# Two row tiles in one 16-bit element of the edge transposes, and codes made by a compare and a 32-bit shift-or

### What does this kernel compute?

```python
e = leaky_relu(feat_1 + feat_2.T, 0.2)          # 4096 x 4096, rank-one sums
att = where(adj > 0, e, NEG_INF)
U = softmax(att, axis=1)
prop_u = U @ x                                  # first propagation
rowsum = sum(U * 0.5 * U, axis=1)
...                                             # feat from x, prop_u, rowsum
pu = U @ feat                                   # second propagation
...                                             # out, then the expert layer on x + out
```

### Which lines change?

The 0/1 signs become bytes. Two row tiles (r = 0, 1) share one 16-bit element, so that a pair of column tiles takes four transposes instead of eight. VectorE makes the compare with the threshold row apart from the transposes, as bytes in a buffer of two slots (two instructions a pair, `levels`), and one instruction a pair over 2 x 128 32-bit words shifts the transposed signs left by one and ors them with the compare. The codes (0, 1, 2, 3) are as before, but the bytes of a 512-row stretch lie in the order (h, i, r) instead of (r, h, i), so both kinds of masks, in both propagations, read them with a step of two bytes and write in the old order. ScalarE's sign instruction of a chunk becomes two (two row tiles and one).

```diff
@@ -108,7 +108,11 @@
         meanvar = pro[:, 1536:1600].rearrange("p (t c) -> p t c", c=2)
 
         adjc = stage[:].rearrange("p (c t w) -> p c t w", c=2, t=SB)
-        natb = nat[:].bitcast(BF16).rearrange("p (c t w) -> p c t w", c=2, t=SB)
+        bits = nat[:, 0:1024].bitcast(U8).rearrange("p (c h w r) -> p c r h w", c=2, h=2, r=2)
+        twins = nat[:, 0:1024].bitcast(BF16).rearrange("p (c h w) -> p c h w", c=2, h=2)
+        level = nat[:, 1024:1536].bitcast(U8).rearrange("p (k q w) -> p k q w", k=2, q=2)
+        levels32 = nat[:, 1024:1536].bitcast(U32).rearrange("p (k q w) -> p k q w", k=2, q=2)
+        edges32 = edges[:].bitcast(U32).rearrange("p (j w) -> p j w", j=T)
         feats = stage[:].rearrange("p (t d) -> p t d", d=F)
         w1 = stage[:, 0:2048].bitcast(F16).rearrange("p (k e h) -> p k e h", k=2, e=E)
         w2s = stage[:, 2048:4096].rearrange("p (e k d) -> p e k d", e=E, k=HH)
@@ -154,7 +158,7 @@
         factors_ready, parts_ready, squares_ready = sem("factors_ready"), sem("parts_ready"), sem("squares_ready")
         diag_ready, colmean_done, quarter_done = sem("diag_ready"), sem("colmean_done"), sem("quarter_done")
         thr_out, thr_in, thr_free = sem("thr_out"), sem("thr_in"), sem("thr_free")
-        v_done = sem("v_done")
+        v_done, level_done = sem("v_done"), sem("level_done")
         gt_done, gt2_done, tp_done, code_done = sem("gt_done"), sem("gt2_done"), sem("tp_done"), sem("code_done")
         pos_ready, neg_ready, ring_free = sem("pos_ready"), sem("neg_ready"), sem("ring_free")
         evac_done, acc_free = sem("evac_done"), sem("acc_free")
@@ -181,6 +185,12 @@
         RING = 4
         PAIRS = T // 2
         BP = JB // 2
+
+        def by_pair(ap):
+            return ap.rearrange("p (h i r) -> p r h i", h=2, r=2)
+
+        def by_tile(ap):
+            return ap.rearrange("p (r h i) -> p r h i", r=2, h=2)
 
         FG = (0, JB, T - SB, T)
         QUARTERS = ((0, 0), (0, 1), (1, 0), (1, 1))
@@ -448,7 +458,8 @@
             def edge_signs(c, landed):
 
                 act.wait_ge(adj_in[c], landed)
-                nc.scalar.activation(natb[:, c, 0:SB - 1], adjc[:, c, 0:SB - 1], ACT.Sign).then_inc(gt_done, 1)
+                nc.scalar.activation(bits[:, c, 0], adjc[:, c, 0:2], ACT.Sign)
+                nc.scalar.activation(bits[:, c, 1, 0], adjc[:, c, 2], ACT.Sign).then_inc(gt_done, 1)
 
             def positive_masks(s, jt, pair, p, coded=False):
 
@@ -456,8 +467,8 @@
                     if not coded:
                         act.wait_ge(code_done, pair * 2 + (q + 1))
                     act.wait_ge(ring_free, pair * 2 + (q + 1))
-                    nc.scalar.activation(ring[:, 0, (2 * p + q) % 4, :],
-                                               edges[:, ds((jt + q) * N + s * W, W)], ACT.Relu,
+                    nc.scalar.activation(by_tile(ring[:, 0, (2 * p + q) % 4, :]),
+                                               by_pair(edges[:, ds((jt + q) * N + s * W, W)]), ACT.Relu,
                                                bias=kpow[:, 1, ds(jt + q, 1)], scale=kpow[:, 0, ds(jt + q, 1)]
                                          ).then_inc(pos_ready, 1)
 
@@ -599,7 +610,7 @@
             def edge_signs(c, landed):
 
                 dve.wait_ge(adj_in[c], landed)
-                nc.vector.tensor_scalar(natb[:, c, SB - 1], adjc[:, c, SB - 1], 0.0, None,
+                nc.vector.tensor_scalar(bits[:, c, 1, 1], adjc[:, c, SB - 1], 0.0, None,
                                         ALU.is_gt).then_inc(gt2_done, 1)
 
             edge_signs(0, 16)
@@ -661,16 +672,23 @@
                                                          hi[:, g, jt + t], ALU.mult, ALU.subtract)
                 return ins
 
+            def levels(s, b, p):
+
+                if not (isinstance(s, int) and isinstance(b, int)) or (s * B + b) * BP + p > 1:
+                    dve.wait_ge(code_done, (s * B + b) * (2 * BP) + (2 * p - 2))
+                for q in range(2):
+                    ins = nc.vector.tensor_scalar(level[:, p % 2, q], thr[:, 1, :],
+                                                  f2[:, ds(b * JB + (2 * p + q), 1)], None, ALU.is_lt)
+                ins.then_inc(level_done, 1)
+
             def codes(s, b, n, p):
 
-
                 dve.wait_ge(tp_done, n * BP + (p + 1))
-                for q in (2 * p, 2 * p + 1):
-                    jt = b * JB + q
-                    nc.vector.scalar_tensor_tensor(
-                        edges[:, ds(jt * N + s * W, W)], thr[:, 1, :], f2[:, ds(jt, 1)],
-                        tp[p % 2][:].bitcast(F16)[:, (q % 2) * W:(q % 2 + 1) * W], ALU.is_lt, ALU.add
-                    ).then_inc(code_done, 1)
+                dve.wait_ge(level_done, n * BP + (p + 1))
+                nc.vector.scalar_tensor_tensor(
+                    edges32[:, ds(b * JB + 2 * p, 2), ds(s * (W // 4), W // 4)],
+                    tp[p % 2][:, 0:W // 2].bitcast(U32).rearrange("p (q w) -> p q w", q=2), 1, levels32[:, p % 2],
+                    ALU.logical_shift_left, ALU.bitwise_or).then_inc(code_done, 2)
 
             def negative_masks(s, jt, pair, p, coded=False):
 
@@ -678,8 +696,8 @@
                     dve.wait_ge(ring_free, pair * 2 + (q + 1))
                     if not coded:
                         dve.wait_ge(code_done, pair * 2 + (q + 1))
-                    nc.vector.tensor_scalar(ring[:, 1, (2 * p + q) % 4, :],
-                                                  edges[:, ds((jt + q) * N + s * W, W)], 2.0,
+                    nc.vector.tensor_scalar(by_tile(ring[:, 1, (2 * p + q) % 4, :]),
+                                                  by_pair(edges[:, ds((jt + q) * N + s * W, W)]), 2.0,
                                                   kpow[:, 2, ds(jt + q, 1)], ALU.is_equal, ALU.mult
                                             ).then_inc(neg_ready, 1)
 
@@ -710,11 +728,14 @@
 
             def step(s, b, prev=None, first=False, last=False):
                 n = s * B + b
+                levels(s, b, 0)
                 for p in range(BP):
                     if p == 0:
                         edge_signs(1, n * 16 + 16)
                     if p == BP // 2 and not last:
                         edge_signs(0, n * 16 + 32)
+                    if p < BP - 1:
+                        levels(s, b, p + 1)
                     codes(s, b, n, p)
                     if first:
                         low_parts(xn, b * JB + 2 * p, b * BP + p + 1, (),
@@ -730,7 +751,7 @@
 
             def superblock(s, first=False, last=False):
                 dve.wait_ge(thr_in, s * 16 + 16)
-                nc.vector.tensor_copy(thr[:, 1, :], thr[:, 0, :])
+                nc.vector.tensor_copy(by_pair(thr[:, 1, :]), by_tile(thr[:, 0, :]))
                 dve.drain().then_inc(thr_free, 1)
                 step(s, 0, None if first else s - 1, first=first)
                 if first:
@@ -993,11 +1014,11 @@
                 pe.wait_ge(gt_done, chunks)
                 pe.wait_ge(gt2_done, chunks)
                 for q in range(2):
-                    for t in range(SB):
+                    for h in range(2):
                         k = (2 * p + q) % CH
                         tr = nc.tensor.transpose(
-                            tp[p % 2][:].bitcast(BF16)[:, q * W + t * P:q * W + (t + 1) * P],
-                            natb[:, (p * 2) // CH % 2, t, k * P:(k + 1) * P], identb[:])
+                            tp[p % 2][:].bitcast(BF16)[:, (q * 2 + h) * P:(q * 2 + h + 1) * P],
+                            twins[:, (p * 2) // CH % 2, h, k * P:(k + 1) * P], identb[:])
                 tr.then_inc(tp_done, 1)
 
             def sums(s, jt, pair, p, first, squares, before=0):
```

### What does the profiler show before the change?

How to read it: one execution, slowest core, us unless ns; L and a number is a source line. 1 busy time by engine, 2 the same in 40 slices (tenths; PEclk the granted TensorE clock), 3 DMA queues, 4 the chain that set the end, 5 groups by cost and what they waited for, 6 DMA issues and landing times.

```text
span 924.2 us, 27523 instructions
## 1 busy us (share of the span) xinstructions
PE 835.7 (90%) x8931; PEld 715.0 (77%) x8931; DVE 731.0 (79%) x1942; ACT 664.6 (72%) x921; POOL 197.9 (21%) x339
## 2 busy tenths in 40 slices
PE   1658899999999999998698999999999999999978
PEld 1647788888888888887576788888888888788846
DVE  7579999999999999998989676685867758577653
ACT  3378878787878787877677668677676877768543
POOL 2086151515151515151610101001010010101000
PEclk9679999999999999999999999999999999999979
DMA  6144566666666666654020101001010010100000
GB/s 183 60 148 139 186 203 199 203 198 201 201 197 203 194 204 193 195 160 127 24 75 6 36 2 46 1 11 34 11 34 0 11 34 11 34 0 24 22 12 12
DMA packets 58214, 88.60 MB, mean 96 GB/s; under 512 B 2712, under 2 KB 21696, under 8 KB 58176
## 3 DMA queue, kind: packets, MB, share of 16 engines
q1 hardware_dynamic: 56048, 81.82, 28.2%
q0 software_dynamic: 2128, 6.31, 2.3%
HBM read 83.91 MB, written 4.21 MB: 95 GB/s over the span
## 4 chain that ended last, share of the span: by engine, by line
PE 73%; DVE 14%; issue 4%; DVEq 3%; ACT 3%; DMA 1%; POOLq 1%; POOL 1%; SPq 0%; ACTq 0%
PE bank L1014 43%; PE bank L1111 12%; PE bank L1099 7%; PE bank L998 5%; DVE ring L681 3%; DVE v L659 2%; DVE edges L670 2%; DVE identb L880 1%; PE bank L987 1%; PE bank L1018 1%; PE bank L1081 1%; ACT ring L459 1%; DMA edges<-in_x 1%; PE bank L980 1%; DVEq L658 1%
## 5 line engine op out<-in xcount | busy, mean ns | idle before, releaser
L1014 PE MATMUL bank<-v,ring 128*128 128x256 f16 (+1 forms) x4096 | 550.2, 273 | 40.3 <-DVE ring L681 20.3
L459 ACT ACTIVATE ring<-edges,kpow 128x512 bf16 (+1 forms) x512 | 399.4, 809 | 114.4 <-PE bank L1018 39.2
L1014 PEld LDWEIGHTS bank<-v,ring 128*128 128x128 bf16 x4096 | 396.2, 98 | 107.9 <-issue 43.2
L1018 PE MATMUL bank<-sq,ring 128*128 (+1 forms) x2048 | 284.6, 167 | 0.0
L681 DVE TENSOR_SCALAR ring<-edges,kpow 128x512 bf16 (+1 forms) x512 | 249.4, 533 | 15.1 <-PE bank L1014 8.2
L670 DVE SCALAR_TENSOR_TENSOR edges<-thr,f,bank 128x512 f32 (+1 forms) x256 | 177.8, 740 | 22.9 <-PE bank L998 22.4
L1018 PEld LDWEIGHTS bank<-sq,ring 128*128 128x128 bf16 x2048 | 192.2, 96 | 3.6
L900 DVE SCALAR_TENSOR_TENSOR x<-bank,identb,x 128x128 f32<-128x128 f32 x256 | 72.0, 344 | 75.2 <-PE bank L1111 74.7
L1099 PE MATMUL bank<-z,stage 128*128 128x512 f16 x384 | 95.4, 385 | 0.9 <-DVE z L798 0.4
L451 ACT ACTIVATE nat<-stage 128x1536 bf16<-128x1536 f32 x64 | 94.1, 1470 | 0.9 <-DVEq L645 0.9
L998 PE MATMUL bank<-identb,nat 128*128 128x128 bf16 x1024 | 78.7, 220 | 13.5 <-POOLq L325 13.5
(11 more groups left out here) (184 smaller groups left out, 644.7 us busy)
## 6 DMA issues: line engine op xcount, KB each, us to landing
stage<-in_adj SPq DMA_DIRECT2D x64, 1024.0 KB, 5.5
edges<-in_x SPq DMA_DIRECT2D x4, 512.0 KB, 6.0
thr<-thr_dram SPq DMA_DIRECT2D x8, 256.0 KB, 5.5
xs<-in_x SPq DMA_DIRECT2D x8, 256.0 KB, 5.6
feat_dram<-xs SPq DMA_DIRECT2D x8, 256.0 KB, 4.7
xs<-in_x POOLq DMA_DIRECT2D x8, 256.0 KB, 3.3
nat<-in_L_gnn_h POOLq DMA_DIRECT2D x8, 256.0 KB, 4.0
nat<-feat_dram POOLq DMA_DIRECT2D x8, 256.0 KB, 3.8
```

Source lines behind the costliest of these rows:

```text
L459: nc.scalar.activation(ring[:, 0, (2 * p + q) % 4, :], edges[:, ds((jt + q) * N + s * W, W)], ACT.Relu, bias=kpow[:, 1, ds(jt + q, 1)], sc ...
L1014: mm = nc.tensor.matmul(acc[t][:, g * 2 * F:(g + 1) * 2 * F], lhs, v[:, g, ds(jt + q, 1), :], start=lead and g == 0, stop=False, skip_grou ...
L1018: mm = nc.tensor.matmul(sqb[:, o:o + 6], lhs, sq[:, ds(jt + q, 1), g, :], start=lead and g == 0 and t == 0, stop=False, skip_group_check=True)
```

### How fast was the old version?

| | |
|---|---|
| time, median of 3 runs | 924.86 us (924.35 to 924.95) |
| span of the profiled execution | 924.2 us |
| busy, whole span | PE 90%, DVE 79%, ACT 72%, POOL 21% |
| busy from 120 to 220 us (first propagation) | PE 94.44 us, DVE 93.31, ACT 80.04, POOL 41.35 |
| busy from 220 to 320 us (first propagation) | PE 95.12 us, DVE 92.66, ACT 79.27, POOL 36.45 |
| busy from 520 to 720 us (second propagation) | PE 198.55 us of 200, DVE 139.16, ACT 144.24 |
| granted TensorE clock, 60 to 420 us | 1.00 |

### Faster or slower?

The edit cost 3.0% of the run time.

The changed kernel takes 951.65 us (median of 4 runs, 951.18 to 952.27), the kernel before 924.61 us on the same chip: a ratio of 1.030, 95% interval 1.028 to 1.031. The change costs 27 us.

What follows compares the result with a forecast made beforehand. The prediction took TensorE and VectorE to limit the first propagation in turns, at about 2.88 us a pair. Of 30 us possible from fewer transposes it counted on a little over half, 17 us: 908 us, between 896 and 921.

Steps and rivals of the forecast that it cites:

- Four transposes less: First propagation, TensorE: four of a pair's eight transposes go, about 0.24 us a pair, 30 us over 128 pairs if TensorE-limited throughout.
- VectorE's prices undisturbed: First propagation: two compares at 429 ns and a 478 ns shift-or, 1.34 us, replace 1.48 us a pair, gaining 0.14.
- ScalarE's split sign: One 1470 ns sign instruction becomes two, 807 and some 1140 ns: about 0.2 us a pair more, ScalarE about 2.4.
- The strongest way to the other side: Strided byte reads slow VectorE's masks from about 430 to 740 ns each; kernel ends near 962 us; chance of slower 0.16.
- The price of the hold-up: Beside GpSimd, compares lose perhaps half a microsecond each for four or five pairs, some 2 us of a superblock's possible 3.8.
- The gain that is left without the hold-up: First propagation: fewer transposes could save 30 us over 128 pairs if TensorE were the limit throughout, 3.8 us a superblock.

### Why was the prediction wrong?

It forecast 908 us (896 to 921), a gain of 17; measured were 951.65, a loss of 27. The main cause is GpSimd's stretch of long row arithmetic, in which VectorE's one-source instructions on SBUF are held up: a compare takes up to 1492 ns there, against a median of 481. The change adds two such compares a pair, where the old code instruction, which takes one of its two sources from PSUM, was not held up (714 to 750 ns in all 256 of them). With GpSimd's rows cut to one column the changed kernel fell from 951.65 to 903.74 us and the old one from 924.28 to 908.10: the rows cost 48 us with the change and 16 without it, and that difference of 32 us is more than the loss of 27. The second cause is that without GpSimd's rows the change brings little, 4.4 us.

Point by point:

- Four transposes less, 0.24 us a pair: right as a price. Four took 0.24 us of the chain, where eight took 0.47.
- VectorE's prices undisturbed: right. Compares 481 ns (priced 429) and shift-or 416 (priced 478) make 1.38 us a pair against the 1.34 of the sum.
- ScalarE's split sign: 1046 and 618 ns are 0.10 us a pair more than before, where the forecast's prices come to 0.24. Whether this cost time was not tried.
- The strongest way to the other side, masks that lose their fast form by reading every second byte: it did not happen. The median mask on VectorE is 481 ns before and after. That its 962 us lies near the measured time is chance. Its sum also slips: 0.62 us a pair less the 0.14 gained is 0.48 and not 0.4, which would have made it some 973.
- The price of the hold-up is the step that failed: the forecast said that it takes back some 2 us of the 3.8 us that a superblock could gain. Its own terms, half a microsecond each for the compares of four or five pairs, give 2 us only if one of the two compares of a pair is held up. Still, as time added on VectorE that is about right. The compares average 540 ns against 481 undisturbed, 1.9 us over the 32 of a superblock, and the masks stretch no more than before (589 against 595 ns). What was left out is the stop of TensorE behind it. In the trace mask, sign and compare stretch to 0.9 to 1.5 us each in turn, ScalarE gets no codes for 3 us, and TensorE stops for 3.6 us where it had stopped for 0.8. From the second to the eighth copy of the threshold row, a superblock takes 49.2 us with the change and 43.0 with GpSimd's rows cut as well; in the kernel before it takes 45.9 and 44.0. So GpSimd costs 6.2 us a superblock with the change and 1.9 without: some 4.2 us more, not 2.
- The gain that is left without the hold-up was mis-sized as well, and by more. Four transposes less were to give 30 us if TensorE were the limit throughout; with GpSimd's rows cut in both kernels the change brings 4.4. A later superblock gets 1.0 us shorter (43.0 against 44.0) and not 3.8: a step of four pairs gains 0.38 us instead of 0.96, and at a step's start TensorE now stops 0.3 us for masks that stand on VectorE behind three pairs of compares, a sign and two shift-ors. The first superblock, which also makes the value tiles, loses: 64.9 us instead of 59.2 with the rows cut, 63.6 instead of 59.2 with them in full. Why it loses was not tried; with the codes made ahead of the next compares it took 60.4 us in the one profiled execution, so the order of the compares seems to matter there.
- Together: 2 us in each of the seven superblocks that meet GpSimd's rows are 14 us, and 30 less 14 is about the forecast gain of 17. The hold-up took 32 us instead of 14, which is 18 us of the miss, and the gain without it was 4.4 instead of 30, which is 26. That is the 44 us between a gain of 17 and a loss of 27.
- With the compares reading PSUM, 743 ns each and never held up, the kernel took 998.41 us. A superblock grew by 6.5 us, as much as its compares had grown, and TensorE still stopped for about 3 to 4 us beside GpSimd. So time added on VectorE counted in full, although VectorE was busy only 261.63 of the 300 us from 120 to 420 in the changed kernel: its share of busy time does not show that TensorE waits for it at certain places.

The fall of TensorE's clock was not in the forecast. In the changed kernel the granted clock from 120 to 420 us is 0.92 against 1.00. Matmuls added at each superblock's start kept it up there and gave 5 us (946.81), and with GpSimd's rows cut no gain that can be told from none (901.60 against 903.74): in the trace a faster TensorE mostly comes sooner to its next wait for VectorE. The clock's share of the stop beside GpSimd was not tried by itself and stays open. So does how the hold-up divides between compares and masks: both are seen to stretch, and the one run that freed the compares made them longer. It is not shown that it takes held-up compares to stop TensorE; masks held up behind a VectorE with less time to spare may do it too. Making the codes ahead of the next compares, on the other hand, gave no change that can be told from noise (949.79).

The Trainium skill's page "SBUF — State Buffer", section "SBUF: two separate sides", describes one pair of ports that VectorE's two-port forms and GpSimd take from each other for whole instructions. The traces agree: a compare on SBUF takes up to 1492 ns beside GpSimd's rows, one of the same size from PSUM 753 at most.

### What carries over to other kernels?

Before an instruction is traded for others, ask not only how long each takes but what it shares: here an instruction with a PSUM source, which GpSimd could not hold up, was replaced by two that it could. Where a second engine works in stretches, price the change inside such a stretch, by the longest durations there and by whether the engine behind runs dry, not by means over the whole stage. And where two engines are both over 90% busy and take turns as the limit, work taken from one can be worth little: 4.4 of some 30 us here, with GpSimd's rows cut. Look at the parts of a stage one by one, too: here the first superblock lost what six others gained.

### What did the hardware show?

A byte read with a step of two costs neither engine anything here (481 ns median on VectorE, 807 ns mean on ScalarE, as with a step of one). The same compare of 512 elements to bytes takes 481 ns from SBUF and 743 ns from PSUM. After TensorE had stood for 2.0 us at a superblock's start in the changed kernel its granted clock fell to 0.50 and was 0.57 in the mean from 258.4 to 262.4 us; in the kernel before stops of 0.8 us beside GpSimd left it at 1.00.
